# K and V projections of a pair of batches as seven block products in place of eight

## The edit

K and V of a pair are computed in 256x256 blocks: seven combinations of the context's blocks times seven combinations of the weight's blocks, for each of K and V. VectorE makes the seven context combinations, ScalarE their high parts and GpSimd their low parts. A block product is twelve matmuls of 256 columns. Four output blocks are built from the seven products: some products add onto a bank that another left, and VectorE and ScalarE add the rest as they read the banks. The normalisation of the softmax moves from VectorE to ScalarE, kt and v of a pair have one buffer in place of two, the context's raw buffer too. The weight combinations are made once, in phase A.

```diff
...
+ORDER = (0, 5, 6, 4, 1, 3, 2)
+NP = len(ORDER)
+HALF = D // 2
...
+def combine(dve, w, p, par, n):
+    raw, part, done = w["ctx"], w["x_sum"], w["x_done"]
+    def less_last(i, h, d):
+        for k in range(2):
+            keys = slice(k * NK, (k + 1) * NK)
+            c = 2 * d + k
+            last = dve.tensor_scalar(part[i][:, keys], raw[:, h, c, 0:NK], raw[:, h, c, NK:KEYS], None, ALU.subtract)
+        return last
+    if n == 0:
+        i = less_last(0, 0, 0)
+    elif n == 1:
+        i = less_last(1, 0, 1)
+    elif n == 2:
+        i = less_last(2, 1, 1)
+    elif n == 3:
+        dve.wait_ge(done, p * NP + 1)
+        for k in range(2):
+            keys = slice(k * NK, (k + 1) * NK)
+            i = dve.scalar_tensor_tensor(part[4][:, keys], raw[:, 1, k, 0:NK], raw[:, 1, k, NK:KEYS],
+                                         part[0][:, keys], ALU.subtract, ALU.subtract)
+    elif n == 4:
+        dve.wait_ge(done, p * NP + 4)
+        i = dve.tensor_tensor(part[5], part[2], part[4], ALU.subtract)
+    elif n == 5:
+        dve.wait_ge(done, p * NP + 5)
+        i = dve.tensor_tensor(part[6], part[5], part[0], ALU.subtract)
+    else:
+        i = dve.tensor_tensor(part[3], part[1], part[5], ALU.subtract)
+    i.then_inc(done, 1)
+def combined_high(act, w, p, par, n):
+    i = ORDER[n]
+    act.wait_ge(w["x_done"], p * NP + (1 if n == 0 else NP))
+    act.copy(w["x_hi"][par][i], w["x_sum"][i]).then_inc(w["x_hi_done"], 1)
+def combined_low(pool, w, p, par, n):
+    i = ORDER[n]
+    if n == 0:
+        pool.wait_ge(w["x_done"], p * NP + NP)
+    pool.wait_ge(w["x_hi_done"], p * NP + (n + 1))
+    pool.tensor_tensor(w["x_lo"][par][i], w["x_sum"][i], w["x_hi"][par][i].bitcast(F32),
+                       ALU.subtract).then_inc(w["x_lo_done"], 1)
...
+            def weight_parts(k):
+                act.wait_ge(weights_in[1 + k], 16)
+                for i in range(NP):
+                    if i in SUMS:
+                        act.wait_ge(sums_done, len(SUMS) * (k + 1))
+                    act.copy(w[kinds[k] + "_hi"][i], whole(k, i)).then_inc(parts_hi, 1)
...
+            for k in range(2):
+                pool.wait_ge(weights_in[1 + k], 16)
+                wait(pool, parts_lo, k * NP)
+                pool.tensor_tensor(whole(k, 4), block_of(k, 0, 1), block_of(k, 1, 1), ALU.add).then_inc(sums_done, 1)
+                pool.wait_ge(sums_done, 4 * k + 1)
+                pool.tensor_tensor(whole(k, 5), whole(k, 4), block_of(k, 0, 0), ALU.subtract).then_inc(sums_done, 1)
+                pool.tensor_tensor(whole(k, 6), block_of(k, 0, 0), block_of(k, 0, 1), ALU.subtract).then_inc(sums_done, 1)
+                pool.wait_ge(sums_done, 4 * k + 2)
+                pool.tensor_tensor(whole(k, 2), block_of(k, 1, 0), whole(k, 5), ALU.subtract).then_inc(sums_done, 1)
+                for i in range(NP):
+                    pool.wait_ge(parts_hi, k * NP + (i + 1))
+                    pool.tensor_tensor(w[kinds[k] + "_lo"][i], whole(k, i), w[kinds[k] + "_hi"][i].bitcast(F32),
+                                       ALU.subtract).then_inc(parts_lo, 1)
...
+        SC = (4, 5, 6, 7)
+        PT, VALUES, OUT = (SC[0], SC[1]), (SC[2], SC[3]), SC[2]
+        BANK = {0: 0, 1: 0, 5: 1, 4: 2, 2: 2, 6: 3, 3: 3}
...
+                def first_read(f):
                     if not project:
                         return
-                    act.wait_ge(proj_mm, p * 8 + (n + 1))
-                    if n < 4:
-                        if n == 0:
-                            wait(act, sc_mm, (p - 1) * 8)
-                        act.activation(kt[:, par, n, :, 0:NK], ps[:, PROJ[n % 2], :].rearrange(
-                            "p (h k) -> p h k", h=2), ACT.Identity, bias=w["bk"][:, n:n + 1]).then_inc(k_done, 1)
+                    act.wait_ge(prod_mm, p * 2 * NP + (f * NP + 1))
+                    wait(act, u_out, p * 2 + f)
+                    act.copy(m1[:], bank(0)).then_inc(m1_out, 1)
+                def first_block(f):
+                    if not project:
+                        return
+                    act.wait_ge(prod_mm, p * 2 * NP + (f * NP + 5))
+                    out = product_out(f, 0, 0)
+                    if f == 0:
+                        wait(act, sc_mm, p * 8)
+                        for e in range(2):
+                            i = act.activation(out[:, e], bank(1)[:, e], ACT.Identity, bias=w["bk"][:, e:e + 1])
+                        i.then_inc(m1_out, 1)
                     else:
-                        if n == 4:
-                            wait(act, pv_mm, (p - 1) * 2)
-                            if isinstance(p, int) and p == 1:
-                                act.wait_ge(w["q_stored"][1], 16 * (NSUP // 2))
-                        act.copy(v[:, par, n - 4, :], ps[:, PROJ[n % 2], :]).then_inc(v_done, 1)
-                def exps(h, groups):
+                        wait(act, pv_mm, p * 2)
+                        if isinstance(p, int) and p == 0:
+                            act.wait_ge(w["q_stored"][1], 16 * (NSUP // 2))
+                        act.copy(out, bank(1)).then_inc(m1_out, 1)
...
+                def norm(h):
+                    if not attend:
+                        return
+                    b = (p - 1) * 2 + h
+                    act.wait_ge(inv_done, b + 1)
+                    for g in range(C):
+                        i = act.activation(sm[:, h, g, 0:NK], sm[:, h, g, 0:NK], ACT.Copy, scale=rinv[:, h, g:g + 1])
+                    i.then_inc(norm_done, 1)
...
+                first_read(0)
+                exps(0)
+                norm(0)
+                exps(1)
+                first_block(0)
                 pt_out(0)
-                evac(4)
-                evac(5)
+                norm(1)
+                first_read(1)
+                highs((0,))
                 pt_out(1)
-                evac(6)
-                evac(7)
+                highs(range(1, NP))
+                first_block(1)
...
+                def second_sum(f):
+                    if not project:
+                        return
+                    produced(f, 2)
+                    dve.wait_ge(m1_out, p * 4 + (2 * f + 1))
+                    wait(dve, cd_out, p * 4 + 2 * f)
+                    dve.tensor_tensor(u[:], bank(5), m1[:], ALU.add).then_inc(u_out, 1)
+                def third_sum(f):
+                    if not project:
+                        return
+                    produced(f, 3)
+                    dve.wait_ge(u_out, p * 2 + (f + 1))
+                    dve.tensor_tensor(t[:], bank(6), u[:], ALU.add).then_inc(bd_out, 1)
+                def block_out(f, b, e, i, other, done):
+                    out = product_out(f, b, e)
+                    if f == 0:
+                        for k in range(2):
+                            last = dve.scalar_tensor_tensor(out[:, k], bank(i)[:, k],
+                                                            w["bk"][:, 2 * e + k:2 * e + k + 1], other[:, k],
+                                                            ALU.add, ALU.add)
+                    else:
+                        last = dve.tensor_tensor(out, bank(i), other[:], ALU.add)
+                    last.then_inc(done, 1)
...
+                mask_rows(0)
+                second_sum(0)
+                third_sum(0)
+                inverse(0)
+                mask_rows(1)
+                block_11(0)
+                combos((0,))
+                block_10(0)
+                combos((1,))
+                inverse(1)
+                block_01(0)
+                mask_next()
+                combos((2, 3))
                 out(0)
-                if ahead:
-                    split(p + 1, 1 - par, 1)
-                elif project:
+                quad_bias()
+                second_sum(1)
+                combos((4, 5))
+                third_sum(1)
+                combos((6,))
+                out(1)
+                block_11(1)
+                quad_split()
+                block_10(1)
+                block_01(1)
...
+                def free(f, n):
+                    if n == 0:
+                        wait(pe, m1_out, p * 4 + 2 * f)
+                    elif n == 1:
+                        wait(pe, u_out, p * 2 + f)
+                    elif n == 2:
+                        wait(pe, bd_out, p * 4 + 2 * f)
+                    elif n == 3:
+                        wait(pe, cd_out, p * 4 + 2 * f)
+                    elif n == 4:
+                        wait(pe, m1_out, p * 4 + (2 * f + 1))
+                    elif n == 5:
+                        wait(pe, bd_out, p * 4 + (2 * f + 1))
+                    else:
+                        wait(pe, cd_out, p * 4 + (2 * f + 1))
+                def product(f, n, before_last=None):
                     if not project:
-                        if ready is not None:
-                            ready()
-                        return
-                    if n == 0:
```

(192 more changed lines are left out.)

233 lines of the change are left out of this document (106 added, 127 removed).

## The computation

```python
def _L0_xattn_ref(query, key, value, mask, Wq, bq, Wk, bk, Wv, bv, Wo, bo):
    q = _split_heads(query @ Wq + bq)
    k = _split_heads(key @ Wk + bk)      # key = value = ctx, (128, 257, 512)
    v = _split_heads(value @ Wv + bv)
    scores = jnp.einsum('bhqd,bhkd->bhqk', q, k) / math.sqrt(DK)
    scores = jnp.where(mask[:, None, :, :] == 0, jnp.float32(-1000000000.0), scores)
    p = jax.nn.softmax(scores, axis=-1)
    x = jnp.einsum('bhqk,bhkd->bhqd', p, v)
    x = x.transpose(0, 2, 1, 3).reshape(query.shape[0], -1, D)
    return x @ Wo + bo

x = x + _L0_xattn_ref(_layernorm(x), ctx, ctx, mask, ...)
x = x + _L0_attn_ref(_layernorm(x), Wqkv, Wout)
x = x + (_layernorm(x) @ W[idx] + b[idx])
```

## Baseline

| | |
|---|---|
| time, median of 3 runs | 2646.09 us |
| the profiled execution | 2648.08 us, span 2646.4 us, mean granted clock 0.991 |
| TensorE busy | 2559.8 us, 97% |
| weight loads | 1996.2 us, 75% |
| VectorE, ScalarE busy | 1279.1 us (48%), 1041.3 us (39%) |
| GpSimd busy | 166.8 us (6%), none of it between 170 and 1,800 us |
| 128x512 eviction on ScalarE, plain or with bias | 586 ns, 688 ns |
| 128x512 tensor-tensor operation on VectorE, on GpSimd | 684 to 692 ns, 1284 to 1325 ns |

### Its profile

One profiled execution on the slowest core, in us unless ns is written; L12 is line 12 of the kernel. 1 busy time (PEld: TensorE's weight loads), 2 busy tenths in 40 slices (PEclk: granted clock), 3 DMA queues, 4 the chain that ended last, 5 costly groups with the idle time before them and its releaser, 6 DMA issues. The chain is left out here.

```text
span 2646.4 us, 64919 instructions
## 1 busy us (share of the span) xinstructions
PE 2559.8 (97%) x25632; PEld 1996.2 (75%) x25632; DVE 1279.1 (48%) x4483; ACT 1041.3 (39%) x2326; POOL 166.8 (6%) x111
## 2 busy tenths in 40 slices
PE   6999999999999999999999999999998999999998
PEld 5877777777777777777777777777776777777776
DVE  8535444444544443454444345444444565454545
ACT  3333334334333433433343343333335444343342
POOL 2000000000000000000000000000002222111222
PEclk9999999999999999999999999999998999999999
DMA  5431121111112111111211111122122011110001
GB/s 194 145 95 55 52 73 56 57 62 58 56 52 71 58 53 66 56 57 52 68 62 52 67 56 58 52 64 65 52 66 89 16 49 49 48 48 16 32 32 49
DMA packets 80059, 162.35 MB, mean 61 GB/s; under 512 B 9477, under 2 KB 25861, under 8 KB 80005
## 3 DMA queue, kind: packets, MB, share of 16 engines
q1 hardware_dynamic: 80004, 161.59, 18.8%
HBM read 136.39 MB, written 25.17 MB: 61 GB/s over the span
## 5 line engine op out<-in xcount | busy, mean ns | idle before, releaser
L625 DVE CUSTOM_DVE_ANT_0 b_sm<-b_ps,b_mask 128x257 f32<-128x257 f32 x512 | 198.4, 421 | 539.5 <-issue 539.3
L64 PE MATMUL b_ps<-wv_hi,split_hi 128*128 128x512 f32 x1024 | 427.9, 418 | 0.0
L64 PE MATMUL b_ps<-split_hi,wk_hi 128*128 128x512 f32 x1024 | 417.5, 408 | 1.7 <-PEq L153 1.7
L64 PE MATMUL b_ps<-wv_hi,split_lo 128*128 128x512 f32 x1024 | 405.5, 396 | 0.0
L64 PE MATMUL b_ps<-wv_lo,split_hi 128*128 128x512 f32 x1024 | 404.8, 395 | 0.0
L64 PE MATMUL b_ps<-split_hi,wk_lo 128*128 128x512 f32 x1024 | 404.7, 395 | 0.0
L64 PE MATMUL b_ps<-split_lo,wk_hi 128*128 128x512 f32 x1024 | 404.0, 395 | 0.0
L552 ACT COPY v<-b_ps 128x512 f32<-128x512 f32 x256 | 150.0, 586 | 598.1 <-PE b_ps L64 598.1
L545 ACT ACTIVATE b_kt<-b_ps,bk 128x512 f32<-128x512 f32 x256 | 176.2, 688 | 492.9 <-PE b_ps L64 492.9
L562 ACT ACTIVATE b_pr<-b_sm,b_low 128x257 f32<-128x257 f32 x512 | 256.3, 503 | 47.7 <-DVE b_low L625 47.7
L64 PEld LDWEIGHTS b_ps<-split_hi,wk_hi 128*128 128x128 f32 x1024 | 191.9, 187 | 94.6 <-issue 54.2
(11 more groups left out here) (166 smaller groups left out, 3624.0 us busy)
## 6 DMA issues: line engine op xcount, KB each, us to landing
raw<-ctx_dram SPq DMA_DIRECT2D x128, 514.0 KB, 4.2
b_mask_raw<-mask_dram SPq DMA_DIRECT2D x256, 64.2 KB, 2.0
raw<-x_scratch SPq DMA_DIRECT2D x16, 1024.0 KB, 5.8
a_x<-x_dram SPq DMA_DIRECT2D x8, 1024.0 KB, 5.1
q_scratch<-v SPq DMA_DIRECT2D x8, 1024.0 KB, 4.6
b_qt<-q_scratch SPq DMA_DIRECT2D x64, 128.0 KB, 2.0
b_x<-x_dram SPq DMA_DIRECT2D x32, 256.0 KB, 2.7
x_scratch<-row SPq DMA_DIRECT2D x32, 256.0 KB, 2.0
```

The lines of the kernel that those rows point to most:

```text
L64: last = eng.matmul(out, w(c), m(c), start=(c == 0 and k == 0), stop=(c == C - 1 and k == 2))
L625: dve.tensor_tensor_reduce(sm[:, h, g, :], ps[:, SC[g], 0:KEYS], mask[:, 1 - par, h, :], -1.0, FAR, ALU.add, ALU.min, low[:, h, g:g + 1]). ...
```

## Timing with the edit

Change in run time: -4.8%.

The kernel after takes 2520.82 us (median of four runs, 2519.94 to 2522.09), the kernel before 2646.9 us beside it: a ratio of 0.9522, 95% interval 0.9506 to 0.9539.

What follows compares the result with a forecast made beforehand. The prediction took TensorE's stream alone to set each pair. From 2646 us it took 64 us of projection savings, added 10 for waits and 10 for the start, giving 2602; it predicted 2,600 us, range 2,535 to 2,700.

Steps and rivals of the forecast that it cites:

- What bounds the kernel: Pair loop: only TensorE's stream sets a pair; VectorE and ScalarE at about 16 to 17 us, GpSimd at 9, fit beside it.
- the price of a matmul of 256 columns: K and V projections: 0.127 us per 256-column matmul, 21.3 us a pair against 22.3, saving 64 us over 64 pairs.
- The weight loads: K and V projections: a load of some 0.10 to 0.11 us should just fit under 256 columns.
- The danger named: Projections: load and columns overlap only in part, 0.15 us interval, 25.2 us, kernel near 2,850 us; slower given 0.25.
- break-even: Projections: the 256-column matmul interval at which the change neither gains nor loses, put at 0.133 us and called close.
- Waits: Pair schedule: 10 us allowed in all; least room, about 1 us, where the last V block leaves its bank.
- The start: Kernel start: splitting fourteen weight combinations on ScalarE and GpSimd holds the first two query projections back by about 10 us.

## Looking back

### Why the prediction was wrong

The direction was right, the size was not: 46 us of gain forecast (2,600 us, the lower end of the range at 2,535), 126 measured (2520.8).

**What bounds the kernel.** Right. The forecast said that TensorE's stream alone sets a pair of batches, and that what VectorE, ScalarE and GpSimd take on fits beside it: 16 to 17 us a pair for each of the first two and 9 for GpSimd. Measured were 17.6, 15.6 and 9.3 us of a pair of 26.49, and TensorE shows no idle time in the loop. With the eighth product of K and of V computed again in the new kernel, and the other engines' work as it was, the time rose from 2520.8 to 2735.5 us; a kernel held elsewhere would have hidden some of it. The pair grew by 3.40 us, of which the 24 added matmuls are 2.84; the rest is lost at the turns of the loop, and its cause stays open.

**The step that failed: the price of a matmul of 256 columns.** The forecast split the 0.2326 us of a 512-column matmul into 0.213 of columns and a fixed 0.02, and kept the fixed part, 0.127 us for half the columns. No fixed part of that size is there. The new kernel starts a matmul of 256 columns every 0.117 to 0.1195 us. The old kernel, when its 512-column matmuls are merely split in two, starts one every 0.1168 us, and takes 2681.2 us in all, 32 more than before, where the forecast's price would have made it 131. Half of 0.2326 is 0.1163: nearly all of the time scales with the columns. The mis-sized term is 168 x (0.127 - 0.1185) = 1.4 us a pair, 91 us over 64 pairs, more than the whole miss of 79. With 0.1185 in its place and all else kept, the forecast's own sum gives about 2,512 us, 9 below the measured time. The main cause of the outcome, a kernel 126 us faster, is therefore one product less in eight at an almost unchanged price per column: 22.3 us of projections a pair became 19.9, and the pair fell from 28.98 to 26.49 us.

The Trainium skill, "TensorE: Matmul & The Clock Gate", section "Back-to-back issue gap", puts the gap of an isolated matmul of N columns at N/2.4 plus 2.5 ns, so with a very small fixed part: an estimate by it is 216 ns for 512 columns and 109 for 256. The traces have 232.6 and 117 to 119.5; they agree that the fixed part is small, and are 7 to 9% above it. For a stream of weight loads and matmuls, which is what this kernel has, the same section of the Trainium skill gives about 131 ns for 512 columns and 81 for 128. The traces have 232.6 and 111.5 and do not agree, so the measured numbers are used.

**The weight loads.** Right, and close to the edge: the forecast took 0.10 to 0.11 us from two loads 0.11 us apart, and said that a load should just fit under 256 columns. With the new kernel's matmuls split again, to 128 columns, they start 0.111 us apart; with the old kernel's split into 320 and 192 columns, those of 192 start 0.111 us apart too, and those of 320 every 0.147. So a load sets the pace below some 240 columns, and columns set it above. The Trainium skill, "TensorE: Matmul & The Clock Gate", section "LDWEIGHTS (loading the stationary operand)", gives a load of P columns of weights P/1.2 ns, which makes 107 for 128 (an estimate by it); the traces have 111.

**The danger named.** Load and columns overlapping only in part, 0.15 us and 2,850 us in all, did not come; the 25% given to slower paid for an unmeasured interval whose break-even, 0.133 us, was thought near. At 0.133 the projections alone come out even; with the 20 us that the forecast added for waits and start, its break-even was 0.131.

**Waits.** 10 us were allowed for them. Between 600 and 1,400 us no idle time of TensorE shows. About 10 us did come, so the size was right by luck, for they came at places that the forecast had not looked at. Nearly 8 are at the end of the cross-attention: a layer norm stands ahead of the masking in VectorE's order, TensorE is idle for 8.48 us in place of 1.71, and then goes on at the lower clock level (granted clock 0.50). About 2 are at its start, at the lower level too.

**The start.** Mis-sized: 10 us forecast, 23.8 measured. The forecast had the extra operations of ScalarE and GpSimd, but not what GpSimd's do to VectorE: steps of 0.16 us took 1.19 us beside them, and the first query projection came 12.4 us late. With GpSimd held back until VectorE had normalised the second group of queries, it started at 25.84 us, exactly as before the change; but the delay then fell mostly on the next group, and the kernel took 2517.1 us in place of 2520.8. Most of the rest is idle time before the first K product, 10.31 us in place of 1.71: the context is split by ScalarE only after the last query evictions (from 149.86 us on), its seven low parts then pass through GpSimd until 159.21, and the cross-attention starts on all engines only after the last of them, though the first was there at 151.87.

Smaller slips: 400 us were divided by 14 pairs for 28.6 us, where the distance of equal operations gives 28.98; the sum did not use it. The forecast also names 0.125 us for 256 columns and then reckons with 0.127; with 0.125 its sum would have been some 20 us lower, at about 2,581.

### What to carry to other kernels

Where TensorE's stream is the bound, cost a changed matmul shape as the larger of a price per column and a price per weight load, and before assuming a fixed part, ask whether the profile has a second shape to fit it from; here a run with a second shape, the old kernel with its matmuls split in two, showed the price by itself. In this kernel 256 columns were the last size at which halving the columns halved the time (0.2326, 0.147, 0.117 to 0.1195 us for 512, 320, 256, then 0.111 for both 192 and 128), so by these prices a further split of the products into 128 columns loses, and the run that did it took 4534.6 us, in part because the granted clock fell to 0.50 in stretches of it. When work moves to GpSimd, look at what VectorE does at the same time (here steps of 0.16 us took 1.2), and place it where VectorE has slack.

### What the runs showed of the hardware beyond that

- VectorE and GpSimd hold each other up. In the start, steps on 128x4 took 1.19 us beside GpSimd's subtractions and 0.16 without them. In the pairs, where GpSimd now makes the low parts, VectorE's 128x512 subtraction of the attention output's parts rose from a mean of 692 to 1667 ns and the copy ahead of it from 427 to 1220; TensorE shows no idle time for it. For the pairs no run held GpSimd back. The Trainium skill, "SBUF — State Buffer", section "Who interferes with whom", says that a VectorE operation with two SBUF inputs contends with a GpSimd operation that reads SBUF, that one in a two-port mode contends with GpSimd too, and that whichever is first holds the shared ports for its whole duration. The traces agree, 1.19 us against 0.16.
- A longer loop seems to cost by itself, though no run took this apart. The new kernel has 382 matmuls a pair in its loop and moved no instructions there. The three kernels with 406 (the old one with its matmuls split in halves or into 320 and 192 columns, the new one with the eighth product) moved 57, 81 and 121 packets of instructions in 800 us, and TensorE stood idle for 0.5 to 1.9 us at turns of the loop. With the new kernel's matmuls split to 128 columns, 550 a pair, there were 77 packets and an idle 2.46 us at a turn; the granted clock then fell to 0.50, and the kernel took 4534.6 us.
